# Mixture-of-experts stages of a decoder kernel: dense masked experts replaced by rows sorted by expert through indirect DMA

## The edit

Stages f0 and f3 are computed by a new function, `routed_experts`; f2 keeps `gated_experts`. A stage first counts, with two matmuls and running sums, how many tokens chose each expert, and gives each pair of token and expert a slot, so that every expert's slots begin at a multiple of 128. GpSimd sends every token row by indirect DMA (one for 128 tokens and one of their choices: 64 in f0, 32 in f3) to its slots in a DRAM buffer. The expert that owns each block of 128 slots is stored to DRAM and read back into a register by the synchronizer, which fetches that expert's weights for the block. The number of blocks is fixed at the most there can be: 79 in f0, 39 in f3. Each block is loaded, transposed, put through its expert and stored to a second DRAM buffer; GpSimd fetches the results back by as many indirect DMAs, and VectorE adds them to `x`, weighted. The shared expert (3 hidden tiles by 4 blocks of tokens) is computed in the old manner, while the rows are sent. The slots (10.4 MB) are cleared by one DMA issued in stage x0. The norms of the first three groups of tokens stand at the end of the stage.

```diff
+ROUTED = {"f0": (4, 2), "f3": (2, 2)}
+def most_blocks(tag):
+    E, top = EXPERTS[tag], ROUTED[tag][0]
+    return (NTOK * top + E * (P - 1)) // P
+def clear_slots(sp, G):
+    n = G.slots.shape[0] // P
+    sp.dma_start(G.slots.rearrange("(p n) f -> p n f", p=P), rows(G.zero[:, 0:D], n)).then_inc(G.slots_clear, 16)
+def routed_experts(nc, G, tag, d, out=None):
+    E, EW = EXPERTS[tag], d[f"{tag}_gate"].shape[2]
+    K = ROUTED[tag][0]
+    NB, F = most_blocks(tag), WIDTH[tag]
+    FH, FR = F // 2, d[f"{tag}_down"].shape[1]
+    W_GU, W_D, S_IN, S_OUT = (d[f"{tag}_{m}"] for m in ("gate_up", "down", "shared_in", "shared_out"))
+    FT = S_IN.shape[0]
+    NS = NBLK * FT
+    XD, WD, YD, GD, XTD = 10, 8, 4, len(G.got_here), 3
+    slots, results = G.slots[0:NB * P, :], G.results[0:NB * P, :]
+    owner_row = nc.dram_tensor(f"{tag}_owners", (1, P), I32, kind="Internal").ap()
+    with Stage(nc, tag, G.owed) as st:
+        R = Route(st, E, K, EW)
+        gate = st.sb("gate", [P, KC, EW])
+        if tag == "f0":
+            NG = 4
+            groups = (st.sb("gbest", [P, TILES, NG]), st.sb("cmp", [P, TILES, NG, NG]), st.sb("tie", [P, TILES, NG, NG]),
+                      st.sb("rank", [P, TILES * NG]), st.sb("keep", [P, TILES * NG]), st.sb("before", [P, NG, NG]))
+        ring = lambda name, shape, deep: [st.sb(f"{name}{u}", shape) for u in range(deep)]
+        lower, ones, mask = st.sb("lower", [P, P]), st.sb("ones", [P, P]), st.sb("mask", [P, E, TILES])
+        upto, key = st.sb("upto", [P, E, TILES]), st.sb("key", [P, TILES, E])
+        past, first, n_blocks, n_past = (st.sb(m, [P, E]) for m in ("past", "first", "n_blocks", "n_past"))
+        over, steps, number = st.sb("over", [P, E, TILES]), st.sb("steps", [P, TILES]), st.sb("number", [P, 1])
+        spots = st.sb("spots", [P, TILES, 8])
+        index = st.sb("index", [P, TILES, K], I32)
+        owner, owner_int = st.sb("owner", [P, 1]), st.sb("owner_int", [P, 1], I32)
+        share, hit = st.sb("share", [P, TILES, K]), st.sb("hit", [P, TILES, E])
+        s_in, s_out = ring("s_in", [P, 4, P], FT), ring("s_out", [P, D], FT)
+        s_act, s_hid = ring("s_act", [P, BLK], 2), ring("s_hid", [P, BLK], 2)
+        xb, xbT = ring("xb", [P, D], XD), ring("xbT", [P, KC, P], XTD)
+        w_gu, w_d = ring("w_gu", [P, KC, 2 * F], WD), ring("w_d", [FR, 2, D], WD)
+        act_g, hid, hidT = ring("act_g", [P, F], 2), ring("hid", [P, F], 2), ring("hidT", [FH, 2, P], 2)
+        yb, got = ring("yb", [P, D], YD), ring("got", [P, K, D], GD)
+        pb = st.ps("pb", [P, 8, BLK])
+        bank = lambda n, w=BLK: pb[:, n, 0:w]
+        wide = lambda n: pb[:, n:n + 2, :].rearrange("p b m -> p (b m)")
+        pl = [bank(b, TPB * EW) for b in range(NBLK)]
+        p_before, p_count = bank(4, TILES * E), bank(6, TILES * E)
+        pg, pu = [bank(0), bank(1)], [bank(2), bank(3)]
+        py = [wide(4).rearrange("p (t e) -> p t e", t=TPB), wide(6).rearrange("p (t e) -> p t e", t=TPB)]
+        pT = [bank(u, KC * P).rearrange("p (k m) -> p k m", k=KC) for u in (0, 1)]
+        pgu = [bank(u, 2 * F) for u in (2, 3)]
+        phT = [bank(u, 2 * P).rearrange("p (k m) -> p k m", k=2) for u in (4, 5)]
+        pyb = [bank(u, D) for u in (6, 7)]
+        (gate_here, consts_here, shared_here, dve_step, scored, logits_kept, chosen_made, ranked, keyed, indexed, owners_made,
+         owners_kept, masked, up_made, silu_done, hid_done, down_made, y_taken) = (
+            st.sem(m) for m in ("gate_here", "consts_here", "shared_here", "step", "scored", "logits_kept", "chosen_made", "ranked",
+                                "keyed", "indexed", "owners_made", "owners_kept", "masked", "up_made", "silu_done", "hid_done",
+                                "down_made", "y_taken"))
+        (x_turned, xT_kept, gu_made, g_done, hidden, h_turned, hT_kept, y_made, y_kept, combined) = (
+            st.sem(m) for m in ("x_turned", "xT_kept", "gu_made", "g_done", "hidden", "h_turned", "hT_kept", "y_made", "y_kept",
+                                "combined"))
+        x_here, w_here, y_sent = ([st.sem(f"{m}{u}") for u in range(deep)] for m, deep in (("x_here", XD), ("w_here", WD), ("y_sent", YD)))
+        sent, got_here = G.sent, G.got_here
+        all_sent, got_base = G.n_sent + TILES * K * 16, list(G.n_got)
...
+        with nc.Block() as block:
+            @block.sync
+            def _(sp):
+                def fetch_w(i):
+                    u = i % WD
+                    if i >= WD:
+                        sp.wait_ge(y_made, i - WD + 1)
+                    e = sp.value_load(owner_row[0:1, i:i + 1], min_val=0, max_val=E - 1)
+                    sp.dma_start(w_gu[u][:, :, :], W_GU[bass.ds(e, 1), :, :, :].rearrange("o p k f -> p (o k) f")).then_inc(w_here[u], 16)
+                    sp.dma_start(w_d[u][:, :, :], W_D[bass.ds(e, 1), :, :, :].rearrange("o p k f -> p (o k) f")).then_inc(w_here[u], 16)
+                def fetch_x(i):
+                    u = i % XD
+                    if i >= XD:
+                        sp.wait_ge(x_turned, i - XD + 1)
+                    sp.dma_start(xb[u][:, :], slots[i * P:(i + 1) * P, :]).then_inc(x_here[u], 16)
+                def store_y(i):
+                    sp.wait_ge(y_kept, i + 1)
+                    sp.dma_start(results[i * P:(i + 1) * P, :], yb[i % YD][:, :]).then_inc(y_sent[i % YD], 16)
+                sp.dma_start(gate[:, :, :], d[f"{tag}_gate"]).then_inc(gate_here, 16)
+                if tag == "f0":
+                    sp.dma_start(groups[5][:, :, :], d["before4"]).then_inc(consts_here, 16)
+                sp.dma_start(lower[:, :], d["not_before"]).then_inc(consts_here, 16)
+                sp.dma_start(steps[:, :], d["steps128"]).then_inc(consts_here, 16)
+                sp.dma_start(number[:, :], d["number"]).then_inc(consts_here, 16)
+                for j in range(FT):
+                    sp.dma_start(s_in[j][:, :, :], S_IN[j]).then_inc(shared_here, 16)
+                    sp.dma_start(s_out[j][:, :], S_OUT[j]).then_inc(shared_here, 16)
+                sp.wait_ge(owners_made, 1)
+                sp.dma_start(owner_row.rearrange("o p -> p o"), owner_int[:, :]).then_inc(owners_kept, 16)
+                sp.wait_ge(owners_kept, 16)
+                for i in range(WD):
+                    fetch_w(i)
+                sp.wait_ge(sent, all_sent)
+                for i in range(XD):
+                    fetch_x(i)
+                for i in range(NB):
+                    store_y(i)
+                    if i + XD < NB:
+                        fetch_x(i + XD)
+                    if i + WD < NB:
+                        fetch_w(i + WD)
+                for b in range(EARLY if out is not None else 0):
+                    sp.wait_ge(normed, b + 1)
+                    sp.dma_start(out[:, of(b), :], G.x_tok[:, of(b), :]).then_inc(out_sent, 16)
+                if out is not None:
+                    sp.wait_ge(out_sent, EARLY * 16)
+            @block.gpsimd
+            def _(pool):
+                pool.memset(ones[:, :], 1.0)
+                pool.memset(mask[:, :, :], 1.0).then_inc(masked, 1)
+                pool.wait_ge(masked, 1)
+                pool.memset(mask[:, :, 0:1], 0.0).then_inc(masked, 1)
+                pool.wait_ge(G.slots_clear, 16)
+                for g in range(NBLK):
+                    pool.wait_ge(indexed, g + 1)
+                    for t in tiles(g):
+                        for k in range(K):
+                            pool.indirect_dma_start(slots, bass.IndirectOffsetOnAxis(index[:, t, k:k + 1], 0), G.x_tok[:, t, :], None
+                                                    ).then_inc(sent, 16)
+                for u in range(YD):
+                    pool.wait_ge(y_sent[u], 16 * len(range(u, NB, YD)))
+                for t in range(TILES):
+                    if t >= GD:
+                        pool.wait_ge(combined, t - GD + 1)
+                    for k in range(K):
+                        pool.indirect_dma_start(got[t % GD][:, k, :], None, results, bass.IndirectOffsetOnAxis(index[:, t, k:k + 1], 0)
+                                                ).then_inc(got_here[t % GD], 16)
+            @block.tensor
+            def _(pe):
+                def score():
+                    pe.wait_ge(gate_here, 16)
+                    for b in range(NBLK):
+                        for t in tiles(b):
+                            at = (t % TPB) * EW
+                            for k in range(KC):
+                                last = pe.matmul(pl[b][:, at:at + EW], G.xT[:, k, t * P:(t + 1) * P], gate[:, k, :],
+                                                 start=(k == 0), stop=(k == KC - 1))
+                        last.then_inc(scored, 1)
+                def count():
+                    flat = R.chosen[:, :, :].rearrange("p t e -> p (t e)")
+                    pe.wait_ge(consts_here, 64 if tag == "f0" else 48)
+                    pe.wait_ge(masked, 2)
```

(299 more changed lines are left out.)

13 lines of the change are left out of this document (6 added, 7 removed).

## The computation

```python
def _L0_ffn_ref(hidden_states, gate_w, w_gate_up, w_down, shared_gate_up, shared_down):
    H, I, E, TOP_K, N_GROUP, TOPK_GROUP, SCALE, SI = 256, 176, 16, 4, 4, 2, 16.0, 352
    ...
    logits = x @ gate_w.T
    grouped = logits.reshape(T, N_GROUP, E // N_GROUP)
    ...
    logits = grouped.reshape(T, E)
    probs = jax.nn.softmax(logits, axis=-1)
    topk_w, topk_ids = jax.lax.top_k(probs, TOP_K)
    topk_w = topk_w * SCALE
    combine = jnp.zeros((T, E), x.dtype).at[rows, topk_ids].add(topk_w)
    def step(acc, ws):
        wgu, wd, c = ws
        y = _silu_and_mul(x @ wgu) @ wd
        return (acc + c[:, None] * y, None)
    out, _ = jax.lax.scan(step, jnp.zeros_like(x), (w_gate_up, w_down, combine.T))
    out = out + _silu_and_mul(x @ shared_gate_up) @ shared_down

def _L3_ffn_ref(x, W_router, We_gate, We_up, We_down, Ws_gate, Ws_up, Ws_down):
    E, TOP_K, D, DE, DS = 8, 2, 256, 176, 352
    shared = jax.nn.silu(x @ Ws_gate) * (x @ Ws_up) @ Ws_down
    scores = jax.nn.softmax(x @ W_router, axis=-1)
    topk_vals, topk_idx = jax.lax.top_k(scores, TOP_K)
    ...
    h = jax.nn.silu(jnp.einsum('td,edh->eth', xf, We_gate)) * jnp.einsum('td,edh->eth', xf, We_up)
    y_all = jnp.einsum('eth,ehd->etd', h, We_down)
    routed = jnp.einsum('etd,te->td', y_all, combine)
    return routed.reshape(b, s, d) + shared
```

## Where the time went without the edit

| | before |
|---|---|
| median of 3 runs | 5363.44 us (5357.41 to 5378.01) |
| profiled execution, span | 5360.5 us |
| PE busy | 4874.2 us (91%) |
| DVE busy | 3104.3 us (58%) |
| ACT busy | 2000.2 us (37%) |
| POOL busy | 858.7 us (16%) |
| DMA packets, bytes | 386222, 325.26 MB |
| HBM read, written | 284.54 MB, 30.63 MB |

### Its profile

The page is one execution under the profiler, slowest core; times in us unless marked ns, Lnnn a source line. Parts: engine busy times, 40 slices in busy tenths (PEclk is TensorE's granted clock), DMA queues, the critical chain, the costliest instruction groups (busy, mean ns, idle before and its releaser), DMA issues. The chain is left out here.

```text
span 5360.5 us, 88019 instructions
## 1 busy us (share of the span) xinstructions
PE 4874.2 (91%) x35704; PEld 3161.6 (59%) x35704; DVE 3104.3 (58%) x5675; ACT 2000.2 (37%) x2716; POOL 858.7 (16%) x1240
## 2 busy tenths in 40 slices
PE   8349998799999999999888999996999998899899
PEld 5235555366666666667465777774555554554555
DVE  7862223778888888884542666666222225766423
ACT  3211111556566565663232555553111111333311
POOL 3310000235253352532110000000000001100000
PEclk8569999799999999999779999996999998899899
DMA  2114443121212212111100000000444441000143
GB/s 62 31 31 127 126 128 90 42 64 50 61 46 56 55 50 59 48 50 27 49 30 19 10 19 10 19 1 16 119 128 128 128 127 45 34 25 25 39 132 122
DMA packets 386222, 325.26 MB, mean 61 GB/s; under 512 B 238915, under 2 KB 281416, under 8 KB 384766
## 3 DMA queue, kind: packets, MB, share of 16 engines
q1 hardware_dynamic: 385822, 319.64, 20.8%
HBM read 284.54 MB, written 30.63 MB: 59 GB/s over the span
## 5 line engine op out<-in xcount | busy, mean ns | idle before, releaser
L662 DVE TENSOR_TENSOR f_act_g<-f_act_g,f_pu 128x512 f32<-128x512 f32 x288 | 197.9, 687 | 1071.7 <-ACT f_act_g L615 1071.6
L615 ACT ACTIVATE f_act_g<-f_pg 128x512 f32<-128x512 f32 x288 | 171.8, 597 | 1275.9 <-PE f_pu L563 1275.9
L3008 DVE SCALAR_TENSOR_TENSOR g_y<-a_f,a_cw,g_y 128x504 f32<-128x504 f32 x714 | 490.2, 728 | 212.5 <-ACT g_y L2869 207.0
L563 PE MATMUL f_pg<-g_xT,f_w_in 128*128 128x512 f32 x1152 | 553.8, 604 | 27.6 <-DMA f_w_in<-in_f_in_w 22.3
L563 PE MATMUL f_pu<-g_xT,f_w_in 128*128 128x512 f32 x1152 | 544.2, 595 | 0.0
L580 PE MATMUL f_py<-f_w_out,f_hidden 128*128 128x256 f32 x2304 | 543.0, 379 | 1.1 <-DVE f_hidden L669 1.1
L580 PEld LDWEIGHTS f_py<-f_w_out,f_hidden 128*128 128x128 f32 x2304 | 437.5, 190 | 179.6 <-issue 134.5
L3171 PE MATMUL a_f<-g_xT,a_w 128*128 128x512 f32 x952 | 447.8, 614 | 22.3 <-DVE g_y L3008 16.8
L563 PEld LDWEIGHTS f_pu<-g_xT,f_w_in 128*128 128x128 f32 x1152 | 221.0, 192 | 280.3 <-issue 280.3
L563 PEld LDWEIGHTS f_pg<-g_xT,f_w_in 128*128 128x128 f32 x1152 | 221.2, 193 | 188.7 <-issue 150.1
L3171 PEld LDWEIGHTS a_f<-g_xT,a_w 128*128 128x128 f32 x952 | 180.9, 196 | 234.7 <-issue 225.1
(11 more groups left out here) (500 smaller groups left out, 8722.6 us busy)
## 6 DMA issues: line engine op xcount, KB each, us to landing
f_w_in<-in_f_in_w SPq DMA_DIRECT2D x288, 256.0 KB, 2.7
f_w_out<-in_f_out_w SPq DMA_DIRECT2D x288, 128.0 KB, 2.8
f_scale<-f_comb SPq DMA_DIRECT2D x280, 128.0 KB, 3.2
f_scale<-f_comb SPq DMA_DIRECT2D x76, 256.0 KB, 3.5
a_c_row<-c_rows SPq DMA_DIRECT2D x128, 128.0 KB, 3.1
a_w<-in_a_w SPq DMA_DIRECT2D x16, 512.0 KB, 3.6
n_blocks<-a_N SPq DMA_DIRECT2D x256, 32.0 KB, 1.7
a_Nd<-n_blocks SPq DMA_DIRECT2D x64, 128.0 KB, 2.3
```

The lines of the kernel that those rows point to most:

```text
L563: last = pe.matmul(out[:, :], w_in[v][:, 2 * c + k, :], G.xT[:, k, b * BLK:(b + 1) * BLK], start=(k == 0), stop=(k == KC - 1))
L662: dve.tensor_tensor(a[:, :], a[:, :], pu[i % 2][:, :], ALU.mult).then_inc(gated, 1)
L3008: last = dve.scalar_tensor_tensor(out, v3(front(n, j)[:, :], SEQ)[:, :, 0:SEQ - back_by], cw[(n // NBLK) % 2][:, j, TAPS - 1 - back_by:TAP ...
```

## Expected

TensorE was taken to bound both stages before the change. Summed terms gave 459 us against 535 (first) and 253 against 304 (last), 127 us saved; with half a chance of slightly cheaper indirect DMAs, 5225 us, range 5110 to 5345.

## Measured

Run time went down by 3.0%.

| | before | after |
|---|---|---|
| median | 5365.76 us (5357.41 to 5378.01, 4 runs) | 5210.54 us (5197.17 to 5216.68, 4 runs) |
| ratio | | 0.9702 (95% interval 0.9682 to 0.9722) |
| profiled execution, span | 5360.5 us | 5211.5 us |
| PE busy | 4874.2 us | 4526.8 us |

The account below looks back on a forecast made before the run.

Parts of the forecast that it names:

- The total: Both routed stages: first 459 us against 535, last 253 against 304, together 127 us saved, giving 5225 us.
- The shared tiles, routing and placement: Ahead of the blocks: 12 shared tiles, 61 us per stage; routing and placement, unhidden, about 20 and 12 us.
- The blocks: Expert blocks, 79 and 39: taken at 3.0 us each, 237 and 117 us.
- The reason given for 3.0 us: Block pace: TensorE needs 2.55 us; 0.81 MB at 285 GB/s at most needs 2.85; synchronizer may bind; 3.0 taken.
- something that may bind as well: Synchronizer work per block, an index read from DRAM and four issues, named as a possible bound without its own time.
- The indirect DMAs: GpSimd's 64 and 32 scatters, then as many gathers: assumed 1.5 us each, with no profile row pricing one.
- The gathers after the last block: End of both routed stages: row gathers stand alone after the last block, 96 and 48 us.
- The exposed scatters: First stage: scatters (96 us) overlap the shared tiles and leave about 30 us exposed.
- Hand-overs and tail: Serial parts of the routed stages: about 15 us each.
- The way to the other side: Indirect DMAs in both stages cost 2.8 us each, adding about 208 us, giving 5440 us; slower had chance 0.12.

## Looking back

### Why the prediction was right

The forecast was 5225 us, faster, and 5210.5 was measured. The main cause of the 155 us is that two stages stopped computing every expert for every token: 88 of 100 hidden tiles (5.1 us each) in the first and 44 of 56 in the last gave way to 79 and 39 blocks, and that TensorE work was the bound. TensorE's busy time fell from 547.8 to 308.1 us in the first stage and from 315.5 to 191.4 in the last; with only the last stage routed the kernel gained 62 us (5304.1 against 5365.8 us), the length that this stage lost in the trace of the full change (331.9 to 269.9 us). Routing the first stage as well brought it to 5210.5 us, 94 us more.

Point by point:

- **The total.** The stages lost more than forecast (107 and 62 us against 76 and 51), and the stages between, put at no change, took 18 us longer in the trace. That the sum came within 15 us owes something to these two errors being of opposite sign. Counted as the forecast counted, from the last scores on, the stages took 537 and 302 us before (535 and 304 forecast) and 431 and 241 after (459 and 253 forecast).
- **The shared tiles, routing and placement** were put at 81 and 73 us; from the last scores to the end of the last shared product it was 79 (361.9 to 440.5 us) and 75 (4962.6 to 5038.0 us).
- **The blocks** were put at 3.0 us each, 237 and 117 us. They took 2.98 and 2.87 us; from the first transposed block to the last product, 239 us (464.4 to 703.8) and 116 us (5037.9 to 5153.9).
- **The reason given for 3.0 us was wrong in its first half, and the number hit partly by luck.** The forecast took 285 GB/s as the most that the DMA engines move, from a share of 0.45 at 128 GB/s, and got 2.85 us per block from the bytes. With the index read left out, the same bytes went at 317 GB/s and the pace was 2.53 us. With half of the weight bytes left out and the read kept, the pace stayed at 2.90. What bound was named only as something that may bind as well, without a price: the synchronizer's queue, which reads each block's expert from DRAM (median 743 ns in the blocks, up to 1127) and then issues four DMAs (mostly 0.34 to 0.43 us each). It waited 3.8 us of 170. Its pace of 2.98 us was nowhere worked out in the forecast, which rounded the 2.85 up; the hit is luck so far. That read and its register work cost the kernel 53 us (5157.7 us without them). The Trainium skill, in Runtime: NRT & Kernel Launch, section The ~15µs preamble/postamble breakdown, puts the register loads from HBM at a kernel's start at about 1.3 us, one round trip for a few words; the loads here, one word each, took 0.44 to 2.18 us (median 0.75). In DMA: Bandwidth & Descriptors, section Specifications, it puts the limit of HBM for one core at about 358 GB/s; the 317 GB/s here lie under it. The 285 GB/s derived from the share were no limit, and the share is no measure of room: it read 1.07 at 317 GB/s.
- **The indirect DMAs** were the largest price without a row. Assumed 1.5 us, measured 1.26 to 1.28. The gathers after the last block took 79.4 and 39.2 us to start, against 96 and 48; with half of them left out the kernel took 5152.0 us, 58.5 less, close to 48 x 1.26 = 60. Of the about 40 us by which the two stages ended shorter than forecast, the gathers are 25 (17 and 9), the hand-overs and tails 10, the first stage's gap 6.
- **The exposed scatters** of the first stage, forecast at 30 us, were a gap of 23.8 us on TensorE. With half of the scatters left out the first stage lost 17 us, not 24: TensorE then waited 4.4 us for VectorE, part of whose additions of the shared result had run in the same gap, and the stretch behind the blocks took 2.5 us more in that trace. In the last stage the scatters ended at 5017 us, before the shared products (5038 us), as forecast.
- **Hand-overs and tail** took 3.4 us (703.8 to 707.2) and 6.6 us (786.6 to 793.2) in the first stage, and as much in the last (5153.9 to 5157.3, 5196.5 to 5203.1), against 15 forecast for each.
- **The way to the other side**, 5440 us, needed 2.8 us per indirect DMA. One took 1.26 to 1.28, so it did not occur.

TensorE's busy time fell by 347 us, and 155 reached the time. The rest went, by the trace, to the gathers with their hand-overs (89 and 49 us with TensorE nearly idle), to the first stage's gap (24 us) and to the slack in the blocks (213.5 us busy of 240 in the first stage, 103.2 of 116 in the last).

### What to carry to other kernels

Replacing dense masked work by sorted rows pays by the columns that TensorE no longer moves, less whatever cannot run beside it; price the gathers first, as a rate (number of indirect DMAs times 1.26 us here), since here they stood alone at the end of the stage. Count what one queue must do per block, register reads from DRAM included: a queue that shows hardly a wait (3.8 us of 170 here) may be the bound, even when a DMA or a buffer is named as what releases the other engines. Leaving work out of that queue shows it: without the register read the blocks went from 2.98 to 2.53 us. Bandwidth was not what one queue lacked here, only issue time: with the read left out it carried 317 GB/s. The Trainium skill says as much in DMA: Bandwidth & Descriptors, section Rules for kernel authors, where spreading DMAs over engines is said not to help bandwidth and to save sequencer issue time only; the 317 GB/s fit this, though no run here spread them.

### What the runs showed of the hardware

- A GpSimd indirect DMA of 128 rows of 1 KB: 0.95 to 0.96 us busy and 0.30 us to the next, in both directions; 2.7 us from issue to landing for the gathers. The rate was nearly the same beside other DMA traffic (scatters, 1.28 us at a DMA share of 0.48 and 1.27 at 0.67) and without (gathers, 1.26 us at 0.35 and 0.46).
- A register load from DRAM on the synchronizer: median 743 ns beside 262 GB/s of DMA traffic, 451 ns beside 177 GB/s (half of the weight bytes left out).
- DMA traffic of 317 GB/s on one core (index read left out), with landing times of 8.3 us (median of the gate and up weights in the blocks) against 3.4 us at 262 GB/s (kernel after). With eight blocks of weights ahead, TensorE hardly waited for it (149.10 of 150 us busy).
- The granted clock stood at 0.50 to 0.51 (1.2 GHz) in stretches with TensorE idle or nearly so, and at 1.00 (2.4 GHz) in the blocks with TensorE busy 130.77 of 150 us.
